# The turn of the attention output behind the second pair of scores, and the early counting passes at other places among the pairs

## The edit

The list of events of a step gets another order; no instruction is added, taken away or altered. In a step that turns both tiles of the step before, `turn_m` stays where it was, and `turn_o` moves behind the second pair of scores of the early part, or to the end of the early part where it has fewer than two pairs. The first three counting passes of a step get the sort keys 0.17, 0.40 and 0.63 of the early part instead of 0.17, 0.50 and 0.83.

```diff
+SOONER = 0.7
...
         early = [((i + 0.5) / first, e) for i, e in enumerate(pairs[:first])]
-        early += [((i + 0.5) / soon, e) for i, e in enumerate(passes[:soon])]
+        early += [((0.5 + SOONER * i) / soon, e) for i, e in enumerate(passes[:soon])]
         out = [e for _, e in sorted(early, key=lambda r: r[0])]
         if self.projects(u):
 
             out.insert(min(1, len(out)), ("project", 0))
             out.insert(min(5, len(out)), ("project", 1))
         elif u and (u - 1) % GT != GT - 1:
-            out[1:1] = self.turns(u - 1)
+            turns = self.turns(u - 1)
+            out[1:1] = turns[:1]
+            if len(turns) == 2:
+                second = [k for k, e in enumerate(out) if e[0] == "a"][1:2]
+                out.insert(second[0] + 1 if second else len(out), turns[1])
         if u < NTB and self.tile(u):
             out.append(("check",))
```

## The computation

```python
# x: (2, 2048, 256); 16 heads of 16; 4 index heads of 64
h   = layernorm(x)
q, k, v = rope(q), rope(k), v                 # from h @ w_qkv.T
dots = einsum('bthd,bsd->bths', qi, ki)       # from h @ w_qi.T, h @ w_ki.T
idx  = (relu(dots) * wi[..., None]).sum(2)    # causal: later keys are -inf
allow = the 128 keys with the largest idx, for each query
attn = softmax(where(allow, q @ k.T / sqrt(16), -inf))
x = x + (attn @ v) @ w_o.T
h = layernorm(x)
x = x + ffn(h)                                # 3 cycles of a small gated network
```

## Baseline

| what | value |
|---|---|
| time, median of 3 runs | 2217.16 us (2208.49 to 2231.25) |
| profiled execution | 2220.8 us, span 2218.7 us |
| PE busy | 1757.0 us (79%) |
| DVE busy | 1580.5 us (71%) |
| ACT busy | 1451.1 us (65%) |
| POOL busy | 710.8 us (32%) |
| mean granted TensorE clock | 0.898 of full speed |

### One profiled run, no edit

The page is one execution under the profiler, slowest core; times in us unless marked ns, Lnnn a source line. Parts: engine busy times, 40 slices in busy tenths (PEclk is TensorE's granted clock), DMA queues, the critical chain, the costliest instruction groups (busy, mean ns, idle before and its releaser), DMA issues. The chain is left out here.

```text
span 2218.7 us, 28650 instructions
## 1 busy us (share of the span) xinstructions
PE 1757.0 (79%) x8844; PEld 659.0 (30%) x8844; DVE 1580.5 (71%) x3338; ACT 1451.1 (65%) x2602; POOL 710.8 (32%) x1098
## 2 busy tenths in 40 slices
PE   7993456787788888887887768787888889958995
PEld 4552112232223222232223223222322232223332
DVE  6662667877887888855776787789678868755455
ACT  3441888877766768475787887767577738834441
POOL 5663334433543451032442443355334000000000
PEclk9996558879988999998998888999899999988997
DMA  3548420000000000013225000000000000011002
GB/s 114 178 117 159 65 35 29 10 21 20 10 10 21 18 19 19 3 28 48 39 39 110 10 11 27 21 11 1 30 1 1 1 9 13 1 59 38 0 1 76
DMA packets 81738, 78.88 MB, mean 36 GB/s; under 512 B 10369, under 2 KB 77569, under 8 KB 81457
## 3 DMA queue, kind: packets, MB, share of 16 engines
q1 hardware_dynamic: 81584, 77.05, 14.9%
HBM read 47.87 MB, written 28.57 MB: 34 GB/s over the span
## 5 line engine op out<-in xcount | busy, mean ns | idle before, releaser
L856 DVE CUSTOM_DVE_ANT_0 work<-ring,work 128x1024 bf16<-128x1024 f32 (+7 forms) x768 | 670.4, 909 | 167.3 <-PE ring L1275 155.8
L1057 ACT ACTIVATE prob<-ring 128x1024 f32<-128x1024 f32 (+3 forms) x552 | 475.8, 884 | 297.8 <-PE ring L1201 294.9
L1199 PE MATMUL ring<-Q,K 99*128 99x512 bf16 (+3 forms) x1280 | 436.2, 371 | 77.0 <-ACT prob L1057 27.8
L1275 PE MATMUL ring<-K,Q 96*128 96x512 bf16 (+3 forms) x1264 | 363.0, 377 | 138.1 <-DVE mx L856 54.9
L1018 POOL TENSOR_TENSOR sc<-sc,relu 128x512 f32<-128x512 f32 (+3 forms) x234 | 270.7, 1157 | 321.8 <-DVE relu L845 204.2
L1201 PE MATMUL ring<-maskT,hide 128*128 128x512 fp8e4 x960 | 348.1, 371 | 0.0
L1143 ACT ACTIVATE unread<-sc,small 128x256 fp8e4<-128x256 f32 (+14 forms) x240 | 301.2, 1255 | 21.7 <-POOL small L982 14.4
L1218 PE MATMUL pO<-prob,V 128*32 128x512 f32 (+3 forms) x2208 | 271.3, 566 | 9.7 <-ACT prob L1057 7.1
L1275 PEld LDWEIGHTS ring<-K,Q 96*128 96x128 bf16 x1264 | 91.7, 100 | 473.3 <-DVE mx L856 191.2
L1199 PEld LDWEIGHTS ring<-Q,K 99*128 99x128 bf16 x1280 | 125.2, 102 | 340.3 <-ACT prob L1057 106.9
L1188 PE MATMUL ring<-kiT,qi_t 64*128 64x512 f32 (+3 forms) x624 | 176.3, 645 | 59.7 <-DMA qi_t<-qi_scratch 33.4
(11 more groups left out here) (185 smaller groups left out, 2405.1 us busy)
## 6 DMA issues: line engine op xcount, KB each, us to landing
qk_parts<-stage SPq DMA_DIRECT2D x16, 768.0 KB, 7.4
K<-qk_parts SPq DMA_DIRECT2D x48, 256.0 KB, 10.0
Q<-qk_parts SPq DMA_DIRECT2D x192, 64.0 KB, 2.4
xn<-x_dram SPq DMA_DIRECT2D x8, 512.0 KB, 7.1
qi_scratch<-qi SPq DMA_DIRECT2D x8, 512.0 KB, 3.1
xg<-x_dram SPq DMA_DIRECT2D x8, 512.0 KB, 4.0
x_scratch<-xg SPq DMA_DIRECT2D x8, 512.0 KB, 3.0
x<-x_scratch SPq DMA_DIRECT2D x8, 512.0 KB, 5.6
```

The costliest lines, as they stand in the source:

```text
L856: dve.tensor_tensor_reduce(out=junk[:, c % 2, 0:w], in0=view(key, w), in1=bias[:, k * PW:k * PW + w], scale=1.0, scalar=-3.0e38, op0=ALU.a ...
L1057: act.activation(prob_at(u, j, p)[:, :, c0:GW], ring[slot][:, :, c0:GW], ACT.Exp, scale=float(DK) ** -0.5).then_inc(taken["exp"], 1)
L1199: mm = pe.matmul(r[:, a, c0:GW], keys(g, h, j * P, P), Q99[g % 2][:, h, c0:GW], start=True, stop=later)
L1275: mm = pe.matmul(r[:, c // 512, 0:cw], Q99[g % 2][0:KR, h, t * P:(t + 1) * P], (first_keys[:, h, :] if u == NT else keys(g, h, k * PW + c, ...
```

## A guess before measuring

It took each step's opening as three engines running against each other, TensorE often late, and the rest as engines taking turns at being last. 2217 - 13 (turn) - 4 (passes) = 2200 us, range 2180 to 2218.

## Measured

Run time went down by 1.4%.

| what | before | after |
|---|---|---|
| time, median | 2220.92 us (4 runs, 2208.49 to 2231.25) | 2188.32 us (4 runs, 2181.28 to 2196.15) |
| ratio | | 0.9859, 95% interval 0.9826 to 0.9891 |
| profiled execution, span | 2220.8 us, 2218.7 us | 2190.8 us, 2189.0 us |
| PE / DVE / ACT busy | 1757.0 / 1580.5 / 1451.1 us | 1744.0 / 1580.2 / 1450.5 us |
| mean granted TensorE clock | 0.898 | 0.904 |

The account below looks back on a forecast made before the run.

Parts of the forecast that it names:

- 13 us from the turn: Openings of attention steps: TensorE fills a pair instead of stopping before the output's turn; half of 27 us counted, 13 us.
- 4 us from the passes: Second and third counting passes about one pair forward: ScalarE's 43.8 us of range waits shrink 14 us, 4 us reaching the end.
- both mechanisms: TensorE's stop behind the first pair filled with work, 13 us; GpSimd's range started sooner by earlier passes, 4 us.
- 27 us within reach: TensorE's stops behind the first pair, in 21 steps that turn both tiles, at 1.28 us each.
- The wide steps: Openings of wide steps: TensorE's stop was only 0.50 us, and ScalarE's passes would hide it anyhow.
- The discount: Rest of a step: TensorE, VectorE and ScalarE alternate as last, so only 4 of 14 us reaches the end.
- The other side: Openings: earlier passes delay exponentials TensorE needs, losing about half a us more than the turn wins; about 2228 us.

## Review

### Why the prediction was right in its direction and short in its size

The forecast was 2200 us: 13 us from the turn and 4 us from the passes. The change won 31 us. 2188.32 us lies inside the stated range of 2180 to 2218 us, but a change within 1%, called the likeliest outcome (0.59), did not come; a gain of more than 1% had been given 0.35. The direction and both mechanisms were right. The range was wide enough to hold a sum that was too small by 14 us, most of it in one term, the passes.

Below, a step's opening is the stretch from its start to the check, at which VectorE waits for TensorE; its rest is what comes behind the check. The start of a step is the last split of the maxima of the step before.

**The main cause.** More than half of the gain goes by one chain that starts sooner in each step, and most of what is left is TensorE's stop in the openings: of the 29.7 us that the span lost, 17.5 went behind the check and 10.0 in the openings. Both edits act on the chain, and the turn acts on the openings as well. The chain: behind the check, TensorE's next ring buffer comes free by an exponential of ScalarE; that exponential stands behind the fourth counting pass; the pass waits for GpSimd's range, and the range for the third pass. Timed apart, the turn moved alone won 18.6 us (ratio 0.9916, 0.9894 to 0.9938) and the passes moved alone 16.2 us (0.9927, 0.9904 to 0.9950). That the wait for the range costs time by itself was tried directly: with the fourth pass put behind the next exponential, and nothing else changed, the kernel before won 9.8 us (0.9956, 0.9926 to 0.9986).

The traces fit this. Counted from the check and summed over the 24 steps from step 5 on that have a check and a fourth pass, the fourth pass began 19.6 us sooner with the whole change and the rests of these steps lost 18.7 us; with the turn alone 9.6 and 9.3 us, with the passes alone 12.0 and 17.8 us. With both turns put behind the second pair it was 20.3 and 18.2 us, but there the openings grew by 34.6 us and the kernel lost 21.3 us. These sums are of one execution each, and rests where nothing was changed differed by 7.1 us between two executions, so that some of the agreement is luck; the share of the rests also holds what the clock gave (below).

**The stop of TensorE in front of the output's turn.** The step of the forecast: 27 us within reach, half of it, 13 us, kept. The stop fell from 35.9 to 13.9 us, and with the turn moved alone the openings of the steps lost 12.7 us. That much was right. The 27 us came from giving each of the 28 stops the mean of 1.28 us; the seven at the ends of steps held only 4.5 us, so that 31.3 us lay within reach, of which 10.0 us stayed. What was left out is that a pair filled in the stop also lets ScalarE finish its passes sooner: the turn alone won 18.6 us, and its rests lost 9.4 us, little more than the 7 us by which executions differ.

**The wide steps.** The forecast let ScalarE's passes hide the stop there. With the turn moved alone the openings of steps 10 to 13 and 26 to 28 changed by 0.1 us at most; in step 10 (query tile 10 of the first batch) VectorE is busy 8.59 of the opening's 8.94 us and ScalarE 8.72 us. Right there, but not in all wide steps: the openings of steps 9 and 29 lost 2.5 and 1.5 us.

**The passes.** This is the term that was mis-sized: the waits for the range were to shrink by 14 us, and of those only "a little over a quarter", 4 us, was to reach the end. The waits did shrink by 13 us with the whole change (43.8 to 30.9 us) and by 11 us with the passes moved alone, but the passes alone won 16.2 us (11 to 21 us by its interval), four times the term. The discount supposed that the other engines are last often enough to hide most of the wait. In step 10 they were not: the fourth pass began 0.6 us sooner behind the check, and TensorE's pause behind it fell by as much, from 1.52 to 0.92 us. There the clock added to it: behind the longer pause TensorE ran at its lower level (starts of matmuls 0.43 us apart in place of 0.22).

**The clock.** It had no term. Sixteen idle matmuls in that pause, in six steps of the kernel before, with no wait taken away, won 6.7 us (ratio 0.9970, 0.9947 to 0.9994). So the clock's falls at such places cost time. How much of the 31 us is of this kind can be estimated from executions with the same mean clock. Four of the kernel before at 0.903 to 0.906 took 2209.1 us on the mean, two of the changed kernel at 0.904 and 0.905 took 2188.3 us: by this estimate some 21 us stand without the clock, and some 10 us came with a higher one. In the same way about 17 us of the turn alone and 11 us of the passes alone stand, and 1 to 2 us of the idle matmuls. The estimate takes few executions, and does not say why the clock was higher in the changed kernel.

**The other side.** The forecast's way to a slower kernel, earlier passes that keep TensorE waiting for exponentials, did not come about on the whole: with the passes moved alone the openings sum to the same. Single openings moved both ways, one from 11.6 to 8.5 us and one from 9.4 to 11.2 us, the latter at a granted clock of 0.55 where it had been 0.82.

### What to carry to other kernels

When two events on one engine are joined by a copy on another, put work between them that fills the copy's time; moving both together only moves the wait, and here made it longer (the stop grew from 35.9 to 64.7 us). Where a short chain (a pass, a few small GpSimd instructions, the next pass) stands in front of the work that frees a shared buffer, its wait can pass on in full to the engine that fills the buffer, so start the chain early or put one piece of the waiting work ahead of it. Don't discount a wait by the share of time in which other engines are busy; look at who pauses behind it in that stretch. And don't read the worth of a change from one step of one execution when the clock differs between executions: time each half of the change apart.

### What the runs showed of the hardware

TensorE's clock can make a short pause cost more than itself. In the kernel before, behind a pause of 1.52 us in step 10, TensorE's granted clock was 0.50 for about 3.4 us (starts of matmuls of 512 columns 0.43 us apart). In the changed kernel, behind a pause of 0.92 us at the same place it went on at 2.4 GHz (0.22 us). With 1.06 us of idle matmuls in an unshortened wait it went on at 2.4 GHz too, and fell later in the same rest.

The length of the pause alone does not decide it. At this place in the four steps of tiles 10 and 11 of both batches, the clock fell at the end of the pause or within 3 us behind it in all four before (pauses of 1.5 to 1.6 us), in two of four with the turn moved alone (1.3 to 1.6 us), and in none of four with both turns behind the second pair (1.4 to 1.5 us). Pauses under 1 us were not always safe: with the whole change it fell in two of the four. One of these, in step 11, with two short pauses one behind the other:

```profile
629.83 0.39 PE L1280 MATMUL ring<-K,Q 96*128 96x512 bf16 x1 [0.95 <-DVE mx L861]
...
630.88 1.14 PE L1280 MATMUL ring<-K,Q 96*128 96x512 bf16 x3 [0.66 <-ACT prob L1062]
...
631.81 0.63 PE L1204 MATMUL ring<-Q,K 99*128 99x512 bf16 x1
...
632.24 0.63 PE L1206 MATMUL ring<-maskT,hide 128*128 128x512 fp8e4 x1
```

What else decides it stays open. The falls do not return at the same places in every execution: the mean clock of the rest of step 10 was 0.93, 1.00, 0.79 and 0.89 before, after, with the turn alone and with the passes alone. With it goes the spread of the times: four executions of the changed kernel lie between 2181.28 us at a mean clock of 0.908 and 2196.15 us at 0.900.
